# Down-projection weights staged as fp32, bank copies moved to ScalarE, and mask gathers in quarter rows

### Which function is being tuned?

```python
xn = layernorm(x)                                    # x: 4 x 4096 x 1024
# attention layer (its own layernorm inside)
h = layernorm(xn) * ln_scale + ln_bias
c_q, c_kv = h @ w_down_q.T, h @ w_down_kv.T          # 1024 -> 512
q, k, v = heads(c_q @ w_up_q.T), heads(c_kv @ w_up_k.T), heads(c_kv @ w_up_v.T)   # 16 heads of 64
q, k = rope(q), rope(k)
s = softmax(q @ k.T / 8) @ v                         # 4096 keys
s = s @ w_out.T + xn
# routed layer: 511 of 4096 tokens
weights = xn @ router_w + router_b
sel = sorted(top 511 of weights)
x_sel, pos_sel, m_sel = xn[sel], pos[sel], mask[sel][:, sel]
x1 = x_sel + attention(rmsnorm(x_sel), pos_sel, m_sel) @ wo
x2 = x1 + gelu(rmsnorm(x1) @ w1) @ w2
f = x;  f[sel] = x2 * w_sel
return x + s * silu(f)                               # plain rows: f is x itself
```

### What does the change do?

The fp32 down weights are loaded by the SyncE queue after x tiles 1 and 3. ScalarE makes an unscaled bf16 copy for the bias term, and VectorE writes the scaled bf16 weights. Only four constants are loaded at the start, the others after x tile 12; the weights of the up projections are issued after tiles 3 and 16. ScalarE copies PA and PB (the value banks). The positions travel with the per-token statistics instead of a gather of their own. The mask is gathered in quarter rows into two buffers, transposed in pieces into three, and written in runs of 512 bytes. The rope of the routed layer has its own function, in which a PSUM bank and a tile of the routed layer serve as temporaries. The plain rows get half tiles of their own (bs has a tile, where it shared osb).

```diff
-MASK_STEPS = 30
+MASK_STEPS = 24
+POS_STEPS = 4
-NCONST = 11
+NCONST = 4
+NLATE = 8
-    bs = osb
+    bs = sb("bs", [128, 512], F32)
...
 (TensorE, head)
-            if it == 2:
-                e.wait_ge(sem["dWD"], 32)
+            if it == 3:
+                e.wait_ge(sem["a_un"], 2)
...
-                    if nc_ == 0:
-                        e.wait_ge(sem["v_gw"], 1)
+                    if nc_ < 2:
+                        e.wait_ge(sem["v_gw"], nc_ + 1)
+                    if nc_ == 3:
+                        e.wait_ge(sem["v_vb"], 1)
...
 (TensorE, first value product of a unit)
-                e.wait_ge(sem["v_fl"], u)
+                e.wait_ge(sem["a_fl"], u)
...
 (VectorE, unit ends)
-        def copies(u):
-
-            e.wait_ge(sem["p_av"], QUADS * (u + 1))
-            if u >= 1:
-                e.wait_ge(sem["v_ot"], u)
-            if 2 * u < BASES:
-                e.wait_ge(sem["dBS"], 64 * (u + 1))
-            e.tensor_copy(osa, PA).then_inc(*c.up(sem["v_own"]))
-            e.tensor_copy(osb, PB).then_inc(sem["v_fl"], 1)
...
 (VectorE, routed layer)
+        def ffn_rope(dst, fp):
+
+            b = turn()
+            e.wait_ge(sem["v_rope"], ropes[0])
+            if frope:
+                e.wait_ge(sem["v_turn"], frope[-1])
+            if fp >= 2:
+                e.wait_ge(sem["v_fo"], fp - 1)
+            e.tensor_copy(r_q, b).then_inc(*c.up(sem["v_own"]))
+            own()
+            e.stream_shuffle(r_s.bitcast(I32), r_q.bitcast(I32), SHUF).then_inc(*c.up(sem["v_own"]))
+            e.tensor_tensor(fot, r_q, fcos, ALU.mult).then_inc(*c.up(sem["v_own"]))
+            own()
+            e.tensor_tensor(b, r_s, fsin, ALU.mult).then_inc(*c.up(sem["v_own"]))
+            own()
+            e.tensor_tensor(dst, fot, b, ALU.add).then_inc(*t.up(sem["v_turn"]))
+            frope.append(t.k)
...
 (VectorE, mask)
-        def mask_rows(n):
-
-            e.wait_ge(sem["dM1"], 16 * (n + 1))
-            if n:
-                e.wait_ge(sem["dMT"], 16 * 4 * n)
-            e.transpose(m2, m1).then_inc(sem["v_mt"], 1)
+        def mask_rows():
+
+            n = masks[0]
+            if n == 32:
+                return
+            n2, bh = divmod(n, 2)
+            h, k = divmod(n2, 4)
+            part = 2 * h + bh
+            if bh == 0:
+                e.wait_ge(sem[f"dMA{n2 % 2}"], 16 * (n2 // 2 + 1))
+            if k == 0 and part >= 3:
+                e.wait_ge(sem[f"dMT{part % 3}"], 64 * (part // 3))
+            e.transpose(m2[part % 3][:, :, k, :], m1[n2 % 2][:, 512 * bh:512 * bh + 512].rearrange("p (b i) -> p b i", b=16)).then_inc(sem["v_mt"], 1)
...
 (VectorE, head)
-            if it == 4:
+            if it in (2, 3):
+                e.wait_ge(sem["dWD" if it == 2 else "dWQ"], 16)
+                st, w = ((skv, wdkv), (sq, wdq))[it - 2]
+                for dc in range(DC):
+                    m = e.tensor_scalar(w[:, dc, :], st[:, dc, :], g2c[:, dc:dc + 1], None, ALU.mult)
+                m.then_inc(sem["v_gw"], 1)
+            if it == 5:
                 e.wait_ge(sem["p_vb"], 1)
-                e.wait_ge(sem["dWD"], 32)
-                e.tensor_copy(vb, cb[0][:, 0:2 * CC]).then_inc(*c.up(sem["v_own"]))
-                for w in (wdkv, wdq):
-                    for dc in range(DC):
-                        m = e.tensor_scalar(w[:, dc, :], w[:, dc, :], g2c[:, dc:dc + 1], None, ALU.mult)
+                e.tensor_copy(vb, cb[3][:, 0:2 * CC]).then_inc(sem["v_vb"], 1)
...
 (ScalarE, head)
+            if it in (2, 3):
+                e.wait_ge(sem["dWD" if it == 2 else "dWQ"], 16)
+                st, w = ((skv, ukv), (sq, uq))[it - 2]
+                e.activation(w, st, AF.Copy).then_inc(sem["a_un"], 1)
...
 (ScalarE, unit ends; called after the exp of key tile 3)
+        def copies(u):
+
+            e.wait_ge(sem["p_av"], QUADS * (u + 1))
+            if u >= 1:
+                e.wait_ge(sem["v_ot"], u)
+            e.activation(osa, PA, AF.Copy).then_inc(*c.up(sem["a_own"]))
+            e.activation(osb, PB, AF.Copy).then_inc(sem["a_fl"], 1)
...
 (SyncE queue, head)
+            if it in (1, 3):
+                st, w = ((skv, wdkv_t), (sq, wdq_t))[it // 2]
+                e.dma_start(out=st, in_=w.rearrange("(c p) o -> p c o", p=128)).then_inc(sem["dWQ" if it == 3 else "dWD"], 16)
+            if it == 12:
+                for dst, src in ((upper, cst["c_upper"]), (ones, cst["c_ones"]), (kpad, cst["c_kpad"]), (before, cst["c_before"]),
+                                 (tok, cst["c_tok"]), (pos, pos_in), (tokhl, cst["c_tokhl"]), (iota, cst["c_iota"])):
+                    e.dma_start(out=dst, in_=src).then_inc(sem["dCL"], 16)
...
 (GpSimd queue, head)
-        for dst, src in ((wdkv, wdkv_t), (wdq, wdq_t)):
-            e.dma_start(out=dst, in_=src.rearrange("(c p) o -> p c o", p=128)).then_inc(sem["dWD"], 16)
```

More of the change, by code:

```diff
@@ L251, in build_program @@
     bx = sb("bx", [128, 512], F32)
-    bs = osb
+    bs = sb("bs", [128, 512], F32)
+    rln, r12, nmr, w_pm = (den[:, NT * k:NT * k + NT] for k in range(4))
+    bn = den[:, 128:152].rearrange("p (a c) -> p a c", a=2)
+    tok, pos = osb[:, 0:NT].bitcast(I32), osb[:, NT:2 * NT].bitcast(I32)
     bxo = bx.bitcast(BF16)[:, 0:512]
@@ L317, in build_program @@
     rwb = ff(52, D)
+    skv = pt.rearrange("p r q -> p (r q)").bitcast(F32).rearrange("p (c o) -> p c o", c=DC)
+    sq = kt.rearrange("p a t -> p (a t)").bitcast(F32).rearrange("p (c o) -> p c o", c=DC)
+    ukv, uq = (cq[:, 2 * k:2 * k + 2, :].rearrange("p a t -> p (a t)").rearrange("p (c o) -> p c o", c=DC) for k in range(2))
+    wjunk = osa.bitcast(BF16)
     pas32 = fb(16, NT * THR).rearrange("p (t c) -> p t c", t=THR)
@@ L324, in build_program @@
     diag = fb(21, 128)
+    mtmp, rank, tokf, ridx = (ff(22 + 0.125 * k, NT) for k in range(4))
+    mhi, mtie, msel = (fb(22.5 + 0.0625 * k, NT) for k in range(3))
+    crep = fb(23, 128)[0:32]
     oh = [fb(56 + k, KSEL) for k in range(4)]
     iota = ff(64, KSEL)
-    digits = fb(60, KSEL)
+    digits, digm = fb(60, KSEL), fb(61, KSEL)
     hnt = fb(0, DC * 512).rearrange("p (c t) -> p c t", c=DC)
@@ L332, in build_program @@
     fcos, fsin = ff(24, 512), ff(26, 512)
-    ln1b = ff(28, D)
+    ln1b = ff(24, D)
     mask = ff(28, 4 * 512).rearrange("p (k q) -> p k q", k=4)
-    m1, m2 = ff(36, 2048), ff(44, 2048)
-    xs = [ff(52 + 4 * j, D) for j in range(2)]
+    m1 = [ff(28 + 4 * k, 1024) for k in range(2)]
+    m2 = [ff(36 + 8 * j, 2048).rearrange("p (b k i) -> p b k i", b=16, k=4) for j in range(3)]
+    xs = [ff(8 + 4 * j, D) for j in range(2)]
     hn = fb(60, D)
-    th, tw, tz = ff(28, 512), ff(30, 512), fi(32, 512)
-    tzf = ff(32, 512)
+    th, tw, tz = ff(62, 512), ff(64, 512), fi(60, 512)
+    tzf = ff(60, 512)
     fq = [fb(36 + 2 * j, 512) for j in range(2)]
@@ L525, in ffn @@
             for k in range(4):
-                m = e.matmul(b[:, k:k + 1], digits[0:2, k * 128:(k + 1) * 128], tokhl[0:2, 2 * NT:2 * NT + 1], start=True, stop=True)
+                e.matmul(b[:, k:k + 1], digits[0:2, k * 128:(k + 1) * 128], tokhl[0:2, 2 * NT:2 * NT + 1], start=True, stop=True)
+                m = e.matmul(b[:, 4 + k:5 + k], digm[0:2, k * 128:(k + 1) * 128], tokhl[0:2, 2 * NT:2 * NT + 1], start=True, stop=True)
             m.then_inc(*t.up(sem["p_turn"]))
@@ L542, in ffn @@
                 yield True
-            for _ in range(10):
+            for _ in range(POS_STEPS + 6):
                 yield None
@@ L692, in tensor_prog @@
                 m.then_inc(sem["p_tp"], 1)
-            if it == 2:
-                e.wait_ge(sem["dWD"], 32)
+            if it == 3:
+                e.wait_ge(sem["a_un"], 2)
                 e.wait_ge(sem["v_b2"], 1)
-                for row, w in ((0, wdkv), (1, wdq)):
+                for row, w in ((0, ukv), (1, uq)):
                     for cs in range(CC):
                         for dc in range(DC):
-                            m = e.matmul(cb[0][:, 4 * row + cs:4 * row + cs + 1], w[:, dc, cs * 128:(cs + 1) * 128], b2bf[:, dc:dc + 1],
+                            m = e.matmul(cb[3][:, 4 * row + cs:4 * row + cs + 1], w[:, dc, cs * 128:(cs + 1) * 128], b2bf[:, dc:dc + 1],
                                          start=(dc == 0), stop=(dc == DC - 1))
@@ L797, in vector_prog @@
         ropes = [0]
-        fls = [0]
+        frope = []
+        masks = [0]
         def turn():
@@ L927, in ffn @@
             e.wait_ge(sem["v_wa"], 1)
+            e.wait_ge(sem["p_c"], c_turns(NBLK - 1))
+            e.wait_ge(sem["dCL"], 16 * NLATE)
+            e.tensor_copy(tokf, tok).then_inc(*c.up(sem["v_own"]))
             e.tensor_reduce(tmp, w_all, AXX, ALU.max, apply_absolute_value=True).then_inc(*c.up(sem["v_own"]))
@@ L1029, in ffn @@
             b = turn()
+            for k in range(4):
+                e.tensor_copy(digm[0:2, 128 * k:128 * k + 128].rearrange("d (g i) -> d g i", g=4),
```

(103 more changed lines are left out.)

91 lines of the change are left out of this document (37 added, 54 removed).

### What does the profiler show before the change?

One profiled execution on the slowest core, in us unless ns is written; L12 is line 12 of the kernel. 1 busy time (PEld: TensorE's weight loads), 2 busy tenths in 40 slices (PEclk: granted clock), 3 DMA queues, 4 the chain that ended last, 5 costly groups with the idle time before them and its releaser, 6 DMA issues.

```text
span 1711.0 us, 30863 instructions; the slowest of 8 cores (1681.3 to 1711.0 us)
## 1 busy us (share of the span) xinstructions
PE 1398.4 (82%) x9715; PEld 570.3 (33%) x9715; DVE 1014.8 (59%) x1965; ACT 1230.6 (72%) x1348; POOL 138.5 (8%) x162
## 2 busy tenths in 40 slices
PE   0798787876686778887788797989999999778996
PEld 0344323322133333433233342433334333333332
DVE  2667468645773368766786548446565575822345
ACT  1576575867575878897678886778688877898881
POOL 2011100021011100000000200001010101100000
PEclk9987777788798999999899899999999999999999
DMA  9433430227379731222313533347143601004555
GB/s 200 136 99 100 52 59 20 55 87 141 77 151 163 140 65 41 63 53 44 93 32 75 114 60 53 37 54 78 29 61 31 78 5 53 27 29 157 173 191 209
DMA packets 193546, 144.78 MB, mean 85 GB/s; under 512 B 139885, under 2 KB 165485, under 8 KB 191954
## 3 DMA queue, kind: packets, MB, share of 16 engines
q0 software_dynamic: 76640, 51.02, 20.2%
q1 hardware_dynamic: 101152, 82.72, 17.1%
q10 hardware_dynamic: 15600, 9.08, 2.0%
HBM read 136.76 MB, written 46.79 MB: 107 GB/s over the span
## 4 chain that ended last, share of the span: by engine, by line
PE 45%; DVE 22%; issue 11%; ACT 10%; DMA 6%; SPq 2%; another core or an unknown queue 1%; DVEq 1%; ACTq 1%
PE PS L768 9%; ACT pt L1527 8%; PE PB L790 7%; PE PA L790 7%; PE PG L667 3%; PE PS L713 3%; DVE r_q L816 3%; PE PG L652 3%; PE PG L461 2%; PE PG L433 2%; PE PG L412 2%; DMA mt_scr<-FA 2%; DVE r_s L818 2%; SPq L1581 2%; DMA a_scr<-bx 1%
## 5 line engine op out<-in xcount | busy, mean ns | idle before, releaser
L1527 ACT ACTIVATE pt<-PS 128x1024 bf16<-128x1024 f32 x1024 | 1019.9, 1026 | 314.4 <-PE PS L768 281.0
L790 PE MATMUL PA<-pt,vt 64*128 64x512 bf16 x2048 | 560.9, 396 | 36.0 <-DVE osb L867 33.9
L790 PE MATMUL PB<-pt,vt 64*128 64x512 bf16 x2048 | 561.6, 397 | 5.4 <-remote 5.3
L768 PE MATMUL PS<-qt,kt 64*128 64x512 bf16 x2048 | 420.5, 399 | 88.6 <-ACT pt L1527 84.4
L790 PEld LDWEIGHTS PA<-pt,vt 64*128 64x128 bf16 x2048 | 195.0, 98 | 139.1 <-issue 66.6
L768 PEld LDWEIGHTS PS<-qt,kt 64*128 64x128 bf16 x2048 | 111.9, 95 | 349.9 <-issue 297.1
L790 PEld LDWEIGHTS PB<-pt,vt 64*128 64x128 bf16 x2048 | 193.5, 98 | 94.6 <-issue 23.8
L816 DVE CAST r_q<-PG 128x512 bf16<-128x512 f32 x112 | 76.8, 686 | 114.5 <-PE PG L412 74.7
L412 PE MATMUL PG<-ckv,wk 128*128 128x512 bf16 x256 | 81.9, 429 | 27.8 <-DVE r_q L816 26.6
L433 PE MATMUL PG<-wv,ckv 128*128 128x128 bf16 x1024 | 78.6, 229 | 8.5 <-DVE vt L843 7.6
L433 PEld LDWEIGHTS PG<-wv,ckv 128*128 128x128 bf16 x1024 | 64.6, 103 | 42.7 <-issue 41.1
(11 more groups left out here) (242 smaller groups left out, 1651.4 us busy)
## 6 DMA issues: line engine op xcount, KB each, us to landing
FA<-x SPq DMA_DIRECT2D x32, 512.0 KB, 3.5
bx<-x SPq DMA_DIRECT2D x32, 256.0 KB
sg_scr<-osb SPq DMA_DIRECT2D x32, 256.0 KB, 2.1
a_scr<-bx SPq DMA_DIRECT2D x32, 256.0 KB, 2.5
mt_scr<-FA SPq DMA_DIRECT2D x32, 256.0 KB, 7.6
FA<-fw POOLq DMA_DIRECT2D x32, 256.0 KB, 4.6
FA<-fw POOLq DMA_DIRECT2D x8, 1024.0 KB, 8.4
FA<-sg_scr SPq DMA_DIRECT2D x16, 512.0 KB, 4.0
```

The costliest lines, as they stand in the source:

```text
L768: m = e.matmul(sb_[:, h * 512:(h + 1) * 512], kt[64 * h:64 * h + 64, p % 2, kc * 128:(kc + 1) * 128], qt[64 * h:64 * h + 64, p % 2, qb * 5 ...
L790: m = e.matmul(PB if h else PA, vt[r, p % 2, k, 64 * h:64 * h + 128], pt[r, k % RING, h * 512:(h + 1) * 512], start=(k + cross == 0), stop ...
L1527: e.activation(pt[:, i % RING, :], s_bank(i), AF.Exp, scale=0.125).then_inc(sem["a_ex"], 1)
```

### What were the times without the change?

| | |
|---|---|
| time, median of 3 | 1706.23 us (1704.09 to 1717.02) |
| profiled execution, its own time | 1712.56 us |
| its span, slowest of 8 cores | 1711.0 us (the others from 1681.3 us) |
| TensorE matmul busy | 1398.4 us, 82% |
| ScalarE busy | 1230.6 us, 72% |
| VectorE busy | 1014.8 us, 59% |
| exp, L1527 | 1024 times, 1026 ns each |
| PA to SBUF on VectorE, L866 | 32 times, 688 ns each |
| indirect and other software DMA (q0) | 76,640 packets, 51.02 MB |
| hardware DMA (q1) | 101,152 packets, 82.72 MB |

### Did it help?

Run time went up by 1.0%.

The changed kernel is slower: the ratio to the kernel before is 1.0105, with a 95% interval of 1.0058 to 1.0152, about 18 us. Some executions of nearly every kernel here have one die, or both, at a lower granted clock and take up to 1852 us; all comparisons leave them out, so the ratios and not the medians count. What is left of the changed kernel are two runs, 1722.62 and 1728.35 us; the kernel before had 1703.01 to 1717.02 us.

The account below looks back on a forecast made before the run. The head was taken as held by constants and full DMA engines, then bound by TensorE from 60 us; unit ends by waits for VectorE's copies. Sum: 1706 - 14 (head) - 10 (unit ends) - 2 (mask, VectorE) = 1680 us, range 1658 to 1702.

Parts of the forecast that it names:

- 14 us in the head: Kernel start: down projections begin near 42 us instead of 56.3, an earlier start moves the head's end; 14 us gained.
- 10 at the unit ends: 31 unit ends: ScalarE's copies remove TensorE's 33.9 us wait for VectorE, some 1.3 us per end stay; 10 us gained.
- the last term: Routed layer's mask work and side work: longer mask runs and VectorE's busy time down about 44 us; 2 us gained.
- The forecast's own terms: Head, before projections: loads about 32 us, unscaled copy 4 (4.9 computed), normalizing tile 3 1.5, transpose 1, copy 1; near 42.
- The way to no gain that I gave: All 32 ends: ScalarE's copies cost 42 us of exp against 34 removed, head gains 8; 1706 us, no separate chance.

### Why was the prediction wrong?

I forecast 1680 us (1658 to 1702), by 14 us in the head, 10 at the unit ends and 2 for the mask and VectorE's lighter load. The kernel became 18 us slower. The main cause is two costs that stood in the diff and that the sum did not hold: a DMA write of the positions placed ahead of plain-row transfers (about 14 us), and a PSUM bank held through a whole rope (about 12 us). With both undone the change took 0.9954 of the time of the kernel before, where it had taken 1.0105.

**The step that failed** was the last term, "with the mask's longer runs I count 2 us more". It is all that the sum has for the routed layer: it counts the mask and VectorE's lighter load, and puts the layer's two other edits at nothing without a reason. Both lie on the path.

1. *The positions' write moved ahead in SyncE's program, +14 us.* SyncE now waits 23.7 us for the statistics' gather and then 15.5 us for the landing of the write, while the store and the load of a plain-row half tile that ScalarE needs for its next activation stand behind it in the same queue. The store, once issued, took 11.3 us to land before the load could go. ScalarE stopped for 17.33 us, and unit 3 took 59.2 us for 43.9. With this placement alone undone the ratio to the kernel before fell from 1.0105 (1.0058 to 1.0152) to 1.0023 (0.9988 to 1.0059) and unit 3 took 43.9 us again. That undoes the two waits together; no run parts them.
2. *The routed rope keeps its PSUM bank to the last addition, +12 us.* With one of two banks held 2.7 us longer, 16 times, TensorE waited 22.1 us on that addition, 14.7 of them for the bank alone. With the bank given back at the first cast as well, the ratio fell on to 0.9954 (0.9935 to 0.9972). With the rope's sine product moved from PSUM to SBUF, as that edit also does, but the bank still held, the changed kernel stayed at 1.0094. The product took 0.69 to 0.70 us in all of these, so its length is not what was gained.

Together they are worth 1.5%, about 26 us, and without them the change is faster than the kernel before by 0.5%, 8 us, still short of the 26 forecast.

**The head, 14 us forecast, about 4 measured.** The constants did stop holding VectorE (12.29 us for 25.52), and both weights were there and scaled by 32 us, as the sum had it. But the down projections began at 51.1 us on average (55.3 before), not at 42. (The forecast's own terms, 32 for the loads, 4 or 4.9 for the copy, 1.5, 1 and 1, add up to 39.5 to 40.4, not to 42, so the miss is larger by them.) From the changed kernel's timeline:

```profile
12.29 0.17 DVE L1306 CAST b2bf<-b2c 128x8 bf16<-128x8 f32 x1 [12.29 <-DMA idbf<-c_idbf]
...
28.79 3.26 DVE L1313 TENSOR_SCALAR FA<-kt,g2c 128x512 bf16<-128x512 f32 x8 [4.02 <-DMA kt<-wdq_t]
...
34.15 3.60 ACT L1509 ACTIVATE cq<-kt 128x4096 bf16<-128x4096 f32 x1
...
45.35 0.17 DVE L1317 COPY vb<-PB 128x8 f32<-128x8 f32 x1 [7.34 <-PE PB L696]
...
47.22 0.29 ACT L1503 ACTIVATE den<-mv,small 128x1 f32<-128x1 f32 x1 [4.01 <-DVE mv L1326]
...
48.91 1.00 ACT L1526 ACTIVATE FA<-PS 128x1024 bf16<-128x1024 bf16 x1
...
50.16 5.76 PE L712 MATMUL PS<-FA 128*128 128x512 bf16 x16
```

I added up loads and copies, and left out the order of the programs. VectorE waits 7.34 us for the bias column ahead of tile 5's statistics. ScalarE has tile 5's row (47.22) ahead of the copy of transposed tile 3 (48.91), and the projections need tile 3. With that wait moved behind tile 5's statistics they began at 45.9 us in the one run of it, 5.2 us earlier, and 4.0 to 4.6 earlier than in the five other runs with the changed head. The rest of the miss is the serial start of tiles 2 and 3 behind ScalarE's two copies of 3.60 us; it was read, not tested.

**The profile I read misled me on the head too.** The slowest core, which the page shows, had a mean granted clock of 0.83 in 60 to 90 us, a mix of its two levels, 1.2 and 2.4 GHz. The windows of the changed kernel on the same core have (busy time of each engine, then clock, DMA share, GB/s):

```profile
60.00:100.00 40.00, 35.84 (x221) 18.06 (x218) 24.83 (x52) 28.30 (x47) 3.88 (x8) 1.00 0.39 116
100.00:150.00 50.00, 42.40 (x272) 22.38 (x272) 38.97 (x81) 34.12 (x56) 8.10 (x12) 0.93 0.43 114
```

In the kernel before, two cores reached the first exp at 213.9 and 215.2 us and the other six at 199.5 to 203.8. On the core shown the first exp is 14.6 us earlier, which looks like my 14 us. It is mostly the clock: on the other six cores the mean moved by 0.5 us, from 200.9 to 200.4. Their projections did start 3.9 us earlier, but their mean clock from there to the first exp was 0.935 for 0.953, and 2% of some 146 us is 3 us (an estimate). In the five other runs with the changed head the first exp came at 197.3 to 198.6 us on average over all cores, 2 to 4 us ahead of those six. So the head is worth about 4 us where the projections start and 0.5 to 4 where it ends.

**The unit ends, 10 us forecast, 11 measured.** The reasoning held: TensorE's wait for the copies fell from 33.9 to 4.5 us, and part of it came back as waits for exps (84.4 to 110.1 us, which also holds the stop in unit 3). With the copies on VectorE again the changed kernel took 0.7% more (1.0172, 1.0131 to 1.0213); this interval overlaps that of the changed kernel, so the 11 us are the least sure of the sizes here. The way to no gain that I gave, ScalarE's copies costing 42 us against 34, did not come: without them the kernel was no faster, and its traces are 10.3 us longer from the first exp to the last.

**The mask.** The packets of the hardware queue fell from 101,152 to 55,136, but the queue's share of the DMA engines only from 17.1 to 16.3%, while its bytes rose from 82.72 to 87.31 MB with the fp32 weights. The Trainium skill, "DMA: Bandwidth & Descriptors", section Specifications, gives 512 bytes as the smallest transfer at line rate. The packet counts show the longer runs, and no run here shows a gain in time from them.

**What stays open.** 14 and 12 us lost against 11 and about 4 won make 11 of the 18 us. With both costs undone the units 7 to 16 still take 484.2 us, 10.5 more than in the kernel before, though unit ends there are cheaper. Over all units the steps to key tiles 9 to 11 take 26.4 us more there than before. The step counts of the mask changed too, and move every later piece of side work against the unit ends. No run separates that. Nor does one separate the clock: over all cores and all runs that count the mean granted clock was 0.950 in the kernel before, 0.941 in the changed kernel and 0.946 with both costs undone.

### What carries over to other kernels?

When a transfer or a wait is moved in an in-order queue, list what stands behind it in that queue and who needs that next; in this kernel a slow DMA with a wait for its landing did no harm right behind the load that another engine needed, and cost 14 us ahead of it. When a PSUM bank from a small pool is taken as scratch space, count the time it is held: here 2.7 us of holding cost 12 us over 16 uses, while the instructions kept their length, and moving the product out of the bank without giving the bank back brought nothing that could be measured. For a head, add up each engine's program order and not only the loads, and compare cores at the same granted clock before calling a lead a gain.

### What did the runs show that was not expected?

Writing 512 positions to DRAM from one column of a tile held the queue, from issue to its next instruction, for 10.0 to 19.7 us over the eight cores of the changed kernel (15.5 on the core shown, 13.5 on average), for 8.4 to 11.8 us later in the program (10.6 on average), and for 7.8 to 9.7 us in the kernel before. The store of a half tile behind it took 10.3 to 20.5 us to land in the changed kernel and 4.1 to 9.8 with the write moved back. Between the changed kernel and the one with the write moved back only its place in the program differs, and so what else the DMA engines were moving. That the times were due to that traffic is argued, not shown.

More than half of a gain at the unit ends (23.1 us) was lost again inside the units (12.9 us). That VectorE's side work then meets other waits is my reading; no run shows it.
